# Delta memory: inverses turned by VectorE, coupling products on 64x64 parts, scan on 32-wide parts

### What is the reference?

```python
A = -(wkb_c @ jnp.swapaxes(wk_c, -1, -2)) * L_mask[None, :, None]
A = jnp.where(strict_lower, A, 0.0)
def ut_body(i, A):
    row = A[..., i, :]
    new_row = row + jnp.einsum('bhnj,bhnjk->bhnk', row, A)
    return A.at[..., i, :].set(new_row)
A = jax.lax.fori_loop(1, C, ut_body, A)
A = A + jnp.eye(C, dtype=A.dtype)          # inverse of a unit triangular 64x64 matrix
v_c = A @ v_c
wk_cum = A @ (wkb_c * decay_exp[None, :, None])
...
def chunk_step(S, xs_i):                   # the scan over 8 chunks
    rk_i, wk_i, v_i, wkc_i = xs_i
    attn = rk_i @ jnp.swapaxes(wk_i, -1, -2) * L_mask[None]
    attn = jnp.where(causal, attn, 0.0)
    v_new = v_i - wkc_i @ S
...
```

### What was edited?

The transposed inverses are no longer computed by matmuls: after T is written, VectorE transposes its 32x32 blocks into TT. For heads of odd r the chunks of a tile are traded (the two halves of the partitions change places), so that TT and V lie where the next product wants them. The coupling products W take 64x64 blocks of the mask, one matmul for two 32x32 ones. The transposed Gram blocks are dropped; a last product T3 is transposed straight from PSUM. In the scan, the two products over all 128 partitions are cut into one for each head, on 32-wide parts. The pieces of the scan have new places between quarters of products.

```diff
-USES = ("W0", "XT", "T0", "TT0", "W1", "T1", "TT1", "W2", "T2", "TT2", "W3", "TT3", "X1", "Y2", "X2")
-SCAN_AT, OUT_AT = 3, 20
+USES = ("W0", "XT", "T0", "W1", "T1", "W2", "T2", "W3", "T3", "X1", "Y2", "X2")
+PLACES = [("T0", k) for k in (1, 2, 3)] + [
+    (f"{m}{l}", k) for l in (1, 2, 3) for m, ks in (("W", (1, 3)), ("T", range(4))) for k in ks]
+OUT_AT = 2 * CHUNKS + 1
...
+def traded(r, a):
+
+    return a ^ 2 * r
+
+
+def place(product, quarter):
+
+    return PLACES.index((product, quarter)) if (product, quarter) in PLACES else None
...  gram_blocks
-                        nc.tensor.matmul(ps[group(a), 4 + hr, col:col + SUB],
-                                         keys_beta(b, q, hr, at, SUB), keys(b, q, hr, at, SUB),
-                                         start=True, stop=True, skip_group_check=True)
-                for hr in range(HQ):
-                    for a in range(4):
-                        at, col = t * P + a * SUB, 256 + (q * TILES + t) * SUB
-                        last = nc.tensor.matmul(ps[group(shift(0, hr % 2, a)), 4 + hr, col:col + SUB],
-                                                keys(b, q, hr, at, SUB), keys_beta(b, q, hr, at, SUB),
+                        last = nc.tensor.matmul(ps[group(a), 4 + hr, col:col + SUB],
+                                                keys_beta(b, q, hr, at, SUB), keys(b, q, hr, at, SUB),
                                                 start=True, stop=True, skip_group_check=True)
...  state_step
-                    last = nc.tensor.matmul(ps[:, 6, q * CH:(q + 1) * CH], S[:, n % 2, q].rearrange("p h d -> p (h d)"),
-                                            wkbT[:, q, b, n * CH:(n + 1) * CH], start=True, stop=True, skip_group_check=True)
+                    for hr in range(HQ):
+                        g = group(hr)
+                        last = nc.tensor.matmul(ps[g, 6, q * CH:(q + 1) * CH], S[g, n % 2, q, hr, :],
+                                                wkbT[g, q, b, n * CH:(n + 1) * CH], start=True, stop=True,
+                                                skip_group_check=True)
...  value_step
-                        nc.tensor.matmul(ps[:, 5, q * 64:(q + 1) * 64],
-                                         wk_dw[rows, b * TILES + t, q * HQ:(q + 1) * HQ, :].rearrange("p h d -> p (h d)"),
-                                         U[rows, t, q * 64:(q + 1) * 64], start=True, stop=True, skip_group_check=True)
+                        for hr in range(HQ):
+                            nc.tensor.matmul(ps[group(hr), 5, q * 64:(q + 1) * 64], wk_dw[rows, b * TILES + t, q * HQ + hr, :],
+                                             U[rows, t, q * 64:(q + 1) * 64], start=True, stop=True, skip_group_check=True)
...  TensorE, products of a level (the loops of W, T and TT of before are taken out)
+            def couple_blocks(b, l, quarter):
+
+                g, q = divmod(quarter, 2)
+                for t in range(TILES):
+                    col = (quarter * TILES + t) * SUB
+                    for r in range(2):
+                        for c in range(2):
+                            rows, out = slice(CH * c, CH * c + CH), CH * (c ^ r)
+                            last = nc.tensor.matmul(bank(b, f"W{l}", r)[out:out + CH, col:col + SUB],
+                                                    M_T[rows, l % 2, 2 * g + r, q, t, :], T[rows, 2 * g + r, q, t, :],
+                                                    start=True, stop=True, skip_group_check=True)
+                return last
+
+            def next_inverses(b, l, quarter):
+                g, q = divmod(quarter, 2)
+                for t in range(TILES):
+                    col = (quarter * TILES + t) * SUB
+                    for r in range(2):
+                        for a in range(4):
+                            y = group(traded(r, a))
+                            last = nc.tensor.matmul(bank(b, f"T{l}", r)[group(a), col:col + SUB],
+                                                    TT[y, b % 2, 2 * g + r, q, t, :], V[y, r, g, q, t, :],
+                                                    start=True, stop=True, skip_group_check=True)
+                return last
...
+                    for k in range(4):
+                        last = couple_blocks(b, l, k)
...
+                        between(b, f"W{l}", k)
                     pe.wait_ge(dve_v, NL * b + l + 1)
...
+                    pe.wait_ge(dve_tt, (NL + 1) * b + l + 1)
+                    for k in range(4):
+                        last = next_inverses(b, l, k)
+                        if k == 3:
                             last.then_inc(pe_ring, 1)
-                        between(b, at)
-                        at += 1
+                        between(b, f"T{l}", k)
...  VectorE
+            def turn_inverses(b):
+
+                T_r = T[:].rearrange("p (g r) q t j -> p r g (q t j)", r=2)
+                out = TT[:, b % 2].rearrange("p (g r) q t j -> p r g (q t j)", r=2)
+                nc.vector.transpose(out[:, 0], T_r[:, 0])
+                low, high = slice(0, CH), slice(CH, P)
+                nc.vector.transpose(out[high, 1], T_r[low, 1])
+                nc.vector.transpose(out[low, 1], T_r[high, 1]).then_inc(dve_tt, 1)
...
+                        if k == 3:
+                            if l < NL - 1:
+                                dve.wait_ge(act_t, (NL - 1) * b + l + 1)
+                                turn_inverses(b)
+                            else:
+                                dve.wait_ge(pe_ring, ring_use(b, f"T{l}") + 1)
+                                nc.vector.transpose(TT[:, b % 2].rearrange("p (g r) q t j -> p r g (q t j)", r=2),
+                                                    pair(b, f"T{l}").rearrange("p (r g x) -> p r g x", r=2, g=2)
+                                                    ).then_inc(dve_tt, 1)
+                        between(b, f"T{l}", k)
```

More of the change, by code:

```diff
@@ L1296 @@
 NL = len(LEVELS)
-SHIFTS = (1, 2, 1, 2, 0)
-USES = ("W0", "XT", "T0", "TT0", "W1", "T1", "TT1", "W2", "T2", "TT2", "W3", "TT3", "X1", "Y2", "X2")
-SCAN_AT, OUT_AT = 3, 20
-TAB = dict(dist=64, neg_strict=64, incl=64, lev0=SUB, lev0T=SUB, levT=NL * CH, ident32=SUB, pos_row=CH, pos=2,
+USES = ("W0", "XT", "T0", "W1", "T1", "W2", "T2", "W3", "T3", "X1", "Y2", "X2")
+PLACES = [("T0", k) for k in (1, 2, 3)] + [
+    (f"{m}{l}", k) for l in (1, 2, 3) for m, ks in (("W", (1, 3)), ("T", range(4))) for k in ks]
+OUT_AT = 2 * CHUNKS + 1
+TAB = dict(dist=64, neg_strict=64, incl=64, lev0=SUB, levT=NL * CH, ident32=SUB, pos_row=CH, pos=2,
            blocks=HQ * DD, one_block=HQ * DD, keep=2, rates=2 * HD + 2)
@@ L1315, in group @@
     return slice(SUB * a, SUB * a + SUB)
-def shift(level, r, a):
-    return a ^ SHIFTS[level] if r else a
+def traded(r, a):
+    return a ^ 2 * r
+def place(product, quarter):
+    return PLACES.index((product, quarter)) if (product, quarter) in PLACES else None
 def delta_tables():
@@ L1336, in delta_tables @@
     own = head[:, None] == cols16[None, :] // DD
-    return [np.maximum(d, 0), -1.0 * (d > 0), d >= 0, -1.0 * low(i32[:, None], c32[None, :]),
-            -1.0 * low(c32[None, :], i32[:, None])] + [level(s) for s in LEVELS] + [
+    return [np.maximum(d, 0), -1.0 * (d > 0), d >= 0, -1.0 * low(i32[:, None], c32[None, :])] + [level(s) for s in LEVELS] + [
             d32 == 0, np.broadcast_to(c64[None, :] + 1, (P, CH)), np.stack([pos + 1, CH - 1 - pos], 1),
@@ L1387, in delta_memory @@
         LT, LW = sb("LT", [P, HD, CH]), sb("LW", [P, HD, CH])
-        LA0, LT0 = sb("LA0", [P, HQ, 2, SUB]), sb("LT0", [P, HQ, 2, SUB])
+        LA0 = sb("LA0", [P, HQ, 2, SUB])
         beta, nbdec = sb("beta", [P, NT, HD]), sb("nbdec", [P, NT, HD])
@@ L1561, in solve_and_gram @@
                 if b is not None:
-                    pe.wait_ge(dve_tt, NL * (b + 1))
+                    pe.wait_ge(dve_tt, (NL + 1) * (b + 1))
                     pe.wait_ge(dve_r, b + 1)
@@ L1581, in solve_and_gram @@
                 if nxt is not None:
-                    pe.wait_ge(dve_t0, 4 * nxt + 4)
+                    pe.wait_ge(dve_t0, 2 * nxt + 2)
                     for t in range(TILES):
@@ L1641, in output, with between @@
                 last.then_inc(pe_y, 1)
-            def between(b, at):
+            def between(b, product, quarter):
+                at = place(product, quarter)
+                if at is None:
+                    return
                 if b == 0:
@@ L1654, in between @@
                 else:
-                    n, part = divmod(at - SCAN_AT, 2)
-                    if 0 <= n < CHUNKS:
+                    n, part = divmod(at, 2)
+                    if n < CHUNKS:
                         if part == 0:
@@ L1664, in levels @@
             def levels(b):
-                at = 0
                 for l in range(NL):
                     if l == 0:
-                        pe.wait_ge(pool_t, 2 * b + 1)
+                        pe.wait_ge(pool_t, b + 1)
                     else:
```

(74 more changed lines are left out.)

### Where does the old version spend its time?

How to read it: one execution, slowest core, us unless ns; L and a number is a source line. 1 busy time by engine, 2 the same in 40 slices (tenths; PEclk the granted TensorE clock), 3 DMA queues, 4 the chain that set the end, 5 groups by cost and what they waited for, 6 DMA issues and landing times. The chain is left out here.

```text
span 4865.3 us, 144953 instructions
## 1 busy us (share of the span) xinstructions
PE 4442.0 (91%) x63640; PEld 2974.4 (61%) x63640; DVE 2874.9 (59%) x3808; ACT 2272.1 (47%) x2592; POOL 2755.8 (57%) x3515
## 2 busy tenths in 40 slices
PE   7799879999999999999866777799999999999997
PEld 3333336776766776776545665467776776777674
DVE  1366147777767777777432222577677677777773
ACT  2254225555555555555410000355555555555553
POOL 0000058777777777777322210677777777777772
PEclk9799989999999999999865555899999999999998
DMA  0000010000000000000000000100000000000000
GB/s 14 5 1 1 4 53 10 11 7 19 2 16 10 15 11 7 2 2 2 1 8 4 5 4 3 53 11 11 15 11 2 16 11 15 11 7 2 2 2 9
DMA packets 14465, 47.84 MB, mean 10 GB/s; under 512 B 3712, under 2 KB 6272, under 8 KB 12032
## 3 DMA queue, kind: packets, MB, share of 16 engines
q1 hardware_dynamic: 13824, 38.42, 2.3%
HBM read 37.37 MB, written 1.05 MB: 8 GB/s over the span
## 5 line engine op out<-in xcount | busy, mean ns | idle before, releaser
L718 POOL TENSOR_TENSOR w_qk<-w_turned 128x1024 f32<-128x1024 f32 x384 | 904.2, 2355 | 116.0 <-DVE w_turned L601 85.8
L596 DVE TENSOR_TENSOR w_turned<-w_ps_qk,w_rot_l 128x1024 f32<-128x1024 f32 x384 | 469.7, 1223 | 713.9 <-ACT w_squares L498 694.6
L255 PE MATMUL w_ps_qk<-w_w_qk,ZT 128*128 128x512 f32 x1536 | 751.2, 612 | 37.5 <-DVE w_turned L601 17.6
L305 PE MATMUL w_ps_y<-w_px,w_w_vo 128*128 128x128 f32 x6144 | 751.2, 276 | 6.9 <-ACT w_px L502 6.7
L305 PEld LDWEIGHTS w_ps_y<-w_px,w_w_vo 128*128 128x128 f32 x6144 | 721.0, 192 | 31.8 <-issue 21.1
L747 POOL TENSOR_TENSOR w_qk<-w_qk,w_inv_norm 128x1024 f32<-128x1024 f32 x384 | 722.9, 1904 | 0.0
L498 ACT ACTIVATE w_squares<-w_ps_qk 128x1024 f32<-128x1024 f32 x384 | 391.2, 1019 | 437.0 <-PE w_ps_qk L255 436.5
L601 DVE TENSOR_TENSOR w_turned<-w_ps_qk,w_rot_l 128x1024 f32<-128x1024 f32 x384 | 466.1, 1214 | 0.0
L605 DVE TENSOR_REDUCE w_sumsq<-w_squares 128x16 f32<-128x1024 f32 x384 | 455.2, 1185 | 0.0
L502 ACT ACTIVATE w_px<-w_ps_t 128x1024 f32<-128x1024 f32 x192 | 196.5, 1024 | 507.0 <-PE w_ps_t L297 507.0
L879 POOL MEMSET n_sel<- 128x512 f32 x6 | 3.2, 527 | 754.9 <-POOLq L1014 362.5
(11 more groups left out here) (256 smaller groups left out, 7545.9 us busy)
## 6 DMA issues: line engine op xcount, KB each, us to landing
w_w_qk<-in_w_qk SPq DMA_DIRECT2D x12, 1024.0 KB, 4.8
w_w_vT<-in_w_vT SPq DMA_DIRECT2D x12, 512.0 KB, 3.7
w_w_o<-in_w_o SPq DMA_DIRECT2D x12, 512.0 KB, 5.1
w_w<-in_w SPq DMA_DIRECT2D x12, 384.0 KB, 3.1
w_w<-in_w SPq DMA_DIRECT2D x12, 192.0 KB, 3.1
XT<-in_x SPq DMA_DIRECT2D x1, 1024.0 KB, 4.5
w_rot<-in_rot SPq DMA_DIRECT2D x2, 512.0 KB, 5.7
out<-XT SPq DMA_DIRECT2D x1, 1024.0 KB, 3.9
```

What stands on the lines that cost most here:

```text
L255: last = nc.tensor.matmul(ps_qk[:, c, :], Z[:, T.col:T.col + P], w_qk[:, T.parity, cols], start=True, stop=True)
L305: last = nc.tensor.matmul(ps_y[:, D.t * P:(D.t + 1) * P].rearrange("p (a v q) -> p a v q", a=2, q=WIN), w_vo[:, D.parity, h, p, :], px[:, ...
L596: nc.vector.tensor_tensor(turned[:, which, 0, :].rearrange("p (h d) -> p h d", d=DH), flat(ps_qk[:]).rearrange("p (h d) -> p h d", d=DH), ...
L718: nc.gpsimd.tensor_tensor(qk[:, T.odd, which, :], turned[:, which, 0, :], turned[:, which, 1, :], ALU.add).then_inc(pool_add, 1)
```

### What were the times without the change?

| | |
|---|---|
| time, median of 3 runs | 4861.91 us (4856.91 to 4863.68) |
| profiled execution | 4867.3 us, its span 4865.3 us |
| TensorE busy in the span | 4442.0 us (91%) |
| VectorE, ScalarE, GpSimd busy | 59%, 47%, 57% |
| the delta memory's levels, solves and scans | about 2500 to 3040 us after the span's start |
| granted TensorE clock there | 0.50 to 0.60 |

### What was expected?

The prediction took TensorE's instruction stream, the count of pairs, to bound the kernel where the change acts. 152 us for fewer pairs minus about 22 us of waits saves 130 of 4862 us: 4732 us, range 4700 to 4775.

### Faster or slower?

The edit saved 3.2% of the run time.

The changed kernel takes 4704.85 us (median of 4 runs, 4701.04 to 4706.69) against 4862.07 us for the kernel before; the ratio is 0.9677, 95% interval 0.9661 to 0.9694. That is 157 us less; forecast were 130 us less, 4732 us, in a range of 4700 to 4775.

The account below looks back on a forecast made before the run.

Parts of the forecast that it names:

- the count of pairs: Where the change acts, TensorE's weight-load and matmul pairs set the time: net 5424 fewer, at 28 ns 152 us saved.
- the deduction of 22 us for waits: In 16 levels, waits for V and T, so far covered by the transposed product, come out: 16 to 24 us lost.
- the last scan in the sum: Last scan, where nothing else runs: narrow products help it, but the scan's 720 added pairs were all charged at 28 ns.
- the sum's terms: Whole kernel: 152 us for 5424 fewer pairs, minus about 22 us of waits, makes 130 us saved of 4862.
- the narrow scan: Scan: 16 narrow products take 0.7 us instead of 1.1 us for four wide; about 25 us less TensorE busy time.
- the 64x64 product: Coupling products: pairs fall from 4096 to 2048, parts run only four abreast, 3.5 to 5 us a product.
- VectorE's turn: VectorE transposes the inverses in three instructions, about 2 us a level, hidden behind the coupling product.
- the feared slow path of 9 us a level: VectorE's f32 transposes at 9 us or more a level give back over 145 us, about 4880 us; slower: chance 0.02.

### Why was the prediction right in its main step, and where it missed?

**Main cause: fewer TensorE instructions where their supply set the pace.** The kernel fell from 4862.07 to 4704.85 us, 157 us, and TensorE executes 5424 pairs of weight load and matmul fewer, 29 ns for each. The forecast took the count of pairs to set the time and priced them at 28 ns, 152 us. That it is the count and not the work is shown by four runs. With only the 64x64 coupling products undone, 2048 pairs came back and 50 us with them, though TensorE's busy time in these products fell from 60.9 to 55.5 us. With the 1024 dropped Gram pairs executed again, 26 us came back, where their busy time is 14 ns each, 14 us; in the trace a stretch with 256 of them grew by 7.2 to 8.1 us, 28 to 31 ns for a pair. The kernel before with only the scan on 32-wide parts, less busy time but 720 pairs more, became 8.8 us slower. And 448 pairs added to the last scan, where few are wanted and TensorE waits for VectorE, cost nothing (ratio to before 0.9678 against 0.9677, the last scan 38.47 us in both). In the trace of before the supply is visible as bursts of exactly 128 pairs 3.47 to 3.59 us apart, with about 2 us idle named issue between them, and one packet of 16.4 KB on the instruction queue for each burst.

**Missed: the deduction of 22 us for waits.** The forecast took off 16 to 24 us, as VectorE's V and ScalarE's T would no longer be covered by the transposed product. TensorE's idle time put down to V and T ahead of these products was about 7 us before and is 9.7 us after (8.3 ahead of the next inverses, 1.4 ahead of the coupling products); by the rows of the weight loads it rose from 7.8 to 14.5 us. That is 3 to 7 us more and not 22, and it is the mis-sized term. A wait that the forecast did not name rose as much: the scan's products waited 15.6 us for VectorE's update, 8.7 us before. Why waits cost so little is not shown. The timeline after suggests that blocks arrive meanwhile, as more than a block's 128 pairs follow a wait without a gap:

```profile
2562.02 2.17 PE L1689 MATMUL a_ps<-a_V,a_TT 32*32 32x32 f32 x189 [1.32 <-DVE a_V L1951]
```

But with the transposes made twice, 7.8 us more of waiting for V took only 1.4 us off the idle time named issue in the same product, and that kernel's delta memory was 7.7 us longer. So a wait is not free in general.

**Missed too: the last scan in the sum.** The forecast said that narrow products would help the last scan, but its sum charged that scan's 180 added pairs at 28 ns, 5 us. It became 7.9 us shorter, 13 us off. In the traces the delta memory saved 163 us: 7.9 us in the last scan and 155 us elsewhere, where the sum's terms, 5604 pairs less the 22 us, make 135 us. The two misses, 20 and 13 us, are the 33 us between 130 and 163; the 157 us of the whole kernel hold 6 us less.

**Right in size, wrong in part: the narrow scan.** Forecast was relief of TensorE by about 25 us of busy time, with the scan's products over all partitions cut into 32-wide ones, and help for the last scan. The pieces do take less (the state product 20.6 us instead of 36.1 us), and the last scan falls from 46.35 to 38.47 us. But before the rest of the change that relief was worth nothing in the levels: alone it cost 8.8 us in all, so about 17 us in the rest of the delta memory against 8 us won in the last scan. Inside the changed kernel it is worth 12 us, give or take 11; in the traces, 7.7 us in the last scan and 7.7 us in the levels with a scan. It is an exchange of pairs for busy time. In the levels it pays only once pairs have been taken away elsewhere.

**Right: the 64x64 product and VectorE's turn.** A coupling product takes 3.8 us busy (60.9 over 16; estimated 3.5 to 5), and 30 ns for a pair is just slower than the supply's 27, so the idle time named issue ahead of the coupling products fell from 36.3 to 3.0 us. Three transposes take 2.1 us a level (estimated about 2); made twice, with 34 us more work, the kernel lost about 5 us, which is not clear of noise. So they are hidden but for little, and the feared slow path of 9 us a level, with the kernel at about 4880 us, is not there.

By runs that undo one part, the 157 us are 50 for the coupling products, 26 for the Gram blocks and 12 for the scan; the rest, about 69 us, is the trade of transposed products for VectorE's transposes with the new order. It takes away 3072 pairs, 83 us at 27 ns. It was not run by itself, and the parts interact, as the scan shows, so this last number, the largest of the four, is only a remainder.

### What carries over to other kernels?

With many small matmuls, compare pairs in a stretch with its time before looking at busy time: when the count in 50 us is nearly the same in stretches of different busy time, and idle time named issue cuts the stream into runs of 128 pairs, instructions are the currency. Then larger blocks, even ones that keep the array busy longer, and work moved to an idle VectorE pay 24 to 29 ns for each pair taken away (here, with TensorE mostly at the lower of its two clock levels), while more, quicker pieces lose. The price holds only where pairs come denser than the supply; beside a dependency wait they are free, and once the count has been cut, busy time counts again, so a part should be measured on the kernel that it goes into.

### What did the runs show of the hardware that was not expected?

- 32-wide pieces side by side: four wide pairs of the scan's state product take 1.12 us, the sixteen narrow ones 0.65 us, though the mean narrow one, by its own record, lasts 304 ns. The Trainium skill's page "TensorEngine Tiling (Array Packing)", section "Key Properties", says that different tiles can execute loads and matmuls in parallel; these durations agree.
- Waits for V and T came to only 3 to 7 us more where 22 were estimated.
- Where GpSimd writes its decayed keys, the scan's two updates of S on VectorE take 2.11 to 2.29 us, once in each of batches 1 to 3, instead of 0.48 us (before, one such pair took 0.98 us and the others 0.48 us), and TensorE then waits 2.04 us for it in batch 1:

```profile
2617.24 2.12 DVE L1899 SCALAR_TENSOR_TENSOR a_S<-a_S,a_total,a_kv 128x64 f32<-128x64 f32 x2
2618.19 2.13 POOL L2037 TENSOR_TENSOR a_wkbT<-a_rkT,a_E 128x512 f32<-128x512 f32 x2
...
2619.70 0.66 PE L1614 MATMUL a_ps<-a_S,a_XTs 128*64 128x64 f32 x4 [2.04 <-DVE a_oT L1904]
```

That the overlap is the cause was only read from the timelines, and not tried.
